# Sums over products as identity passes on TensorE in the run-in

**Profile.** How to read it: one execution, slowest core, us unless ns; L and a number is a source line. 1 busy time by engine, 2 the same in 40 slices (tenths; PEclk the granted TensorE clock), 3 DMA queues, 4 the chain that set the end, 5 groups by cost and what they waited for, 6 DMA issues and landing times.

```text
span 1198.6 us, 21078 instructions
## 1 busy us (share of the span) xinstructions
PE 1110.6 (93%) x6568; PEld 781.5 (65%) x6568; DVE 843.9 (70%) x1647; ACT 850.5 (71%) x2018; POOL 445.5 (37%) x280
## 2 busy tenths in 40 slices
PE   3368899998989989899999999999999999999998
PEld 2245576675756657576677767677776767767665
DVE  7896978969698796975656666565666656565543
ACT  4166777867776786778778687877868787686774
POOL 7784838559384774930202121030211103021100
PEclk8589999999999999999999999999999999999999
DMA  4023322323323323332332333233243233234340
GB/s 123 0 63 71 88 66 68 88 48 83 88 55 76 83 59 76 88 73 60 89 71 61 88 88 70 70 88 73 67 96 88 63 77 88 66 76 97 89 98 9
DMA packets 56597, 88.85 MB, mean 74 GB/s; under 512 B 8552, under 2 KB 15216, under 8 KB 56560
## 3 DMA queue, kind: packets, MB, share of 16 engines
q1 hardware_dynamic: 56560, 88.38, 31.3%
HBM read 3.68 MB, written 2.10 MB: 5 GB/s over the span
## 4 chain that ended last, share of the span: by engine, by line
PE 73%; DVE 15%; issue 5%; ACT 4%; POOL 1%; DVEq 0%; DMA 0%; ACTq 0%; POOLq 0%
PE heads_out L1469 17%; PE turned L1454 14%; PE scores L1446 8%; PE scores L1447 7%; PE side L1482 4%; DVE neg_max L1029 4%; DVE a_s L1081 4%; PE misc L1391 3%; PE misc L1393 3%; PE misc L1392 3%; PE side L1505 3%; DVE s_o L1115 2%; ACT probs L778 2%; PE misc L1418 2%; PE side L1493 1%
## 5 line engine op out<-in xcount | busy, mean ns | idle before, releaser
L1029 DVE TENSOR_REDUCE neg_max<-scores 128x1 f32<-128x512 f32 x512 | 344.0, 681 | 139.1 <-PE scores L1447 139.0
L778 ACT ACTIVATE probs<-scores,neg_max 128x512 f32<-128x512 f32 x512 | 356.6, 697 | 65.1 <-DVE neg_max L1029 63.9
L784 ACT ACTIVATE probs_t<-turned 128x512 f32<-128x512 f32 x512 | 308.2, 602 | 91.4 <-PE turned L1454 89.7
L1454 PE MATMUL turned<-ident,probs 128*128 128x128 f32 x2048 | 311.8, 275 | 27.5 <-ACT probs L778 26.4
L1454 PEld LDWEIGHTS turned<-ident,probs 128*128 128x128 f32 x2048 | 246.9, 141 | 97.2 <-ACT probs L778 50.5
L628 POOL TENSOR_TENSOR scale_w<-gate,recip 128x512 f32<-128x512 f32 x63 | 66.0, 1047 | 542.7 <-DVE recip L1034 422.5
L1446 PE MATMUL scores<-k_lo,q_rows 128*128 128x512 f32 x512 | 257.6, 503 | 1.7 <-DMA k_twice<-k_hi 1.1
L1469 PE MATMUL heads_out<-probs_t,v_sb 128*64 128x512 f32 x1008 | 230.2, 598 | 0.0
L1447 PE MATMUL scores<-k_twice,q_rows 128*128 128x512 f32 x512 | 202.6, 396 | 0.0
L1469 PEld LDWEIGHTS heads_out<-probs_t,v_sb 128*64 128x64 f32 x1008 | 66.8, 136 | 117.7 <-issue 115.8
L1446 PEld LDWEIGHTS scores<-k_lo,q_rows 128*128 128x128 f32 x512 | 97.2, 190 | 64.1 <-issue 55.6
(11 more groups left out here) (194 smaller groups left out, 1516.0 us busy)
## 6 DMA issues: line engine op xcount, KB each, us to landing
q_rows<-q_hi SPq DMA_DIRECT2D x126, 256.0 KB, 3.8
k_twice<-k_hi SPq DMA_DIRECT2D x252, 128.0 KB, 2.8
q_rows<-q_lo SPq DMA_DIRECT2D x126, 128.0 KB, 3.7
out_dram<-x_all SPq DMA_DIRECT2D x7, 256.0 KB, 2.4
x_all<-in_L_attn_a_x_dram SPq DMA_DIRECT2D x2, 256.0 KB, 2.9
probs_t<-in_L_ffn_Wkv_dram SPq DMA_DIRECT2D x1, 512.0 KB
probs_t<-in_L_ffn_Wq_dram SPq DMA_DIRECT2D x1, 256.0 KB
wo<-in_L_ffn_Wo_dram SPq DMA_DIRECT2D x1, 256.0 KB
```

The lines of the kernel that those rows point to most:

```text
L778: nc.scalar.activation(probs[:, u % 4, :], scores[u % 3][:, :], ACT.Exp, bias=neg_max[:, u:u + 1], accum_out=row_sum[:, u:u + 1]).then_inc ...
L784: nc.scalar.activation(probs_t[:, h % 4, :, t * P:(t + 1) * P], turned[u % 2][:, :].rearrange("p (c q) -> p c q", c=NT), ACT.Copy)\
L1029: nc.vector.tensor_reduce(neg_max[:, u:u + 1], scores[u % 3][:, :], AX.X, ALU.max, negate=True)\
L1454: last = nc.tensor.transpose(tile_of(turned[u % 2], c), probs[:, u % 4, c * P:(c + 1) * P], ident[:, :])
```

**Starting point.**

| what | value |
|---|---|
| median of 3 runs | 1200.48 us |
| the profiled execution, its own time | 1200.29 us |
| its span in the profile | 1198.6 us |
| PE (TensorE) busy | 1110.6 us, 93% |
| DVE (VectorE) busy | 843.9 us, 70% |
| ACT (ScalarE) busy | 850.5 us, 71% |
| POOL (GpSimd) busy | 445.5 us, 37% |

**Reference program.**

```python
def attn_a(x, Wq, Wk, Wv, Wfc):                 # x: (8, 512, 128), 16 heads of 8
    Q, K, V = (x @ W.T).reshape(b, s, 16, 8)    # for W in Wq, Wk, Wv
    scores = einsum('bshd,bstd->bsht', Q, K) / sqrt(8)   # over the heads h, t of ONE position s
    attn = softmax(scores, axis=-1)
    out = einsum('bsht,bstd->bshd', attn, V).reshape(b, s, 128)
    return out @ Wfc.T

x = x + attn_a(layernorm(x), ...)
x = x + ffn(layernorm(x), ...)                  # 8 heads of 64, full softmax over 512 positions, top-3 gates
x = x + attn_b(layernorm(x), ...)               # bucketed linear attention
x = x + ffn(layernorm(x), ...)
```

**Patch.** Five of the first job's eight sums are made by TensorE: for every summed index k a matmul with the identity as the stationary operand and the k-th strided slice of the product as the moving one, accumulated in PSUM, so 8 matmuls of 256 columns for a score sum and 16 of 128 columns for a value sum. The results lie in the PSUM bank of the tile's q, k, v, and the softmax and the last normalising product read them there. The products are divided anew: VectorE makes four (scores 0 and 2, values 0 and 3) in two buffers, GpSimd four. The softmax goes tile by tile instead of by pairs of tiles, the normalisation in three parts. On TensorE the q, k, v products of entry 1 come after the first four sums, and on ScalarE their four copies out of PSUM, and the copies of weights beside them, come after both exponentials.

```diff
@@ -137,7 +137,7 @@
         s_ot = sb("s_ot", [P, T])
         s_o = sb("s_o", [P, NT, C])
         a_prod = sb("a_prod", [P, 2, AH * AH * AD])
-        a_own = probs[:, :, :].rearrange("p a t -> p (a t)")
+        a_own = (probs[:, :, :].rearrange("p a t -> p (a t)"), probs_t[:, 1, :, :].rearrange("p a t -> p (a t)"))
         a_s = sb("a_s", [P, NT * AH, AH])
         a_p = sb("a_p", [P, NT * AH, AH])
         a_max = sb("a_max", [P, NT * AH])
...
@@ -332,7 +334,9 @@
             return misc_read(n - 1, ORDER["start" if phase == "first" else "loop"][-1])
 
 
-        OWN_SCORES, OWN_VALUES = (0, 2), (3,)
+        OWN_SCORES, OWN_VALUES = (0, 2), (0, 3)
+
+        TENSOR_SUMS = ((0, 0), (0, 2), (0, 3), (1, 0), (1, 3))
         START_POOL = 2 * NT - len(OWN_SCORES) - len(OWN_VALUES)
 
         def pool_products(m):
@@ -475,6 +479,8 @@
         QKV_BANKS = ((heads_out, scores[2], turned[0], turned[1]), (scores[0], scores[1], misc, side))
         start_max = heads_out[:, 0:NT * AH]
         start_rec = heads_out[:, NT * AH:2 * NT * AH]
+        own_max = heads_out[:, 3 * C:3 * C + NT * AH]
+        own_rec = heads_out[:, 3 * C + NT * AH:4 * C]
         start_ws = misc_bank[:, 0:FH]
 
         def side_qkv_of(m):
@@ -638,7 +644,7 @@
                 a_scores_product(nc.gpsimd, qkv, qkv, prod_of(m, 0, t)).then_inc(a_prod_ready, 1)
 
             def a_values_step(m, t):
-                if t % 2 == 0:
+                if t % 2 == 0 or isinstance(m, int) and m == 0:
                     pool.wait_ge(a_p_ready, m * 2 + (t // 2 + 1))
                 pool.wait_ge(a_prod_used, pool_products(m) + (pool_at(m, 1, t) + 1))
                 a_values_product(nc.gpsimd, side_qkv_of(m)[:, t, :], t, prod_of(m, 1, t)).then_inc(a_prod_ready, 1)
@@ -684,8 +690,8 @@
 
             a_scores_step(0, 1)
             a_scores_step(0, 3)
-            for t in range(NT - 1):
-                a_values_step(0, t)
+            a_values_step(0, 1)
+            a_values_step(0, 2)
             a_scores_step(1, 0)
             a_scores_step(1, 1)
             f_rstd_step(0)
@@ -873,14 +879,14 @@
             nc.scalar.activation(b_w[:, :], scores[1][:, 0:3 * C], ACT.Copy).then_inc(w_copied, 1)
             nc.scalar.activation(b_out[:, :], scores[1][:, 3 * C:4 * C], ACT.Copy).then_inc(w_copied, 1)
             side_xt("start", 1, "a", 1)
-            for t in range(NT):
-                side_qkv("start", 1, "a", 1, t)
             act.wait_ge(ones_done, 2)
             a_exp(0, 0)
             weights_hi()
-            act.wait_ge(a_own_summed, 1)
+            a_exp(0, 1)
+            for t in range(NT):
+                side_qkv("start", 1, "a", 1, t)
+            act.wait_ge(s_qkv_ready, 2 * NT)
             weights_beside()
-            a_exp(0, 1)
             side_ot("start", 0)
             for task in ORDER["start"]:
                 misc_step("start", -1, task)
...
@@ -1058,38 +1064,71 @@
                 dve.wait_ge(s_rstd_ready, side_seq(layer, m) + 1)
                 xn_step(m, s_mv, s_rstd, s_xn, s_xn_ready)
 
-            def own_scores(links, t):
-
-                at = OWN_SCORES.index(t)
-                if at:
-                    dve.wait_ge(a_own_summed, at)
+            def own_scores(t):
+
                 dve.wait_ge(s_qkv_ready, t + 1)
-                links.link(a_scores_product(nc.vector, s_qkv[:, t, :], QKV_BANKS[0][t], a_own[:, :]))
-
-            def own_values(links, t):
+                a_scores_product(nc.vector, s_qkv[:, t, :], QKV_BANKS[0][t], a_own[OWN_SCORES.index(t)])\
+                    .then_inc(own_made, 1)
+
+            def own_values(t):
                 at = OWN_VALUES.index(t)
-                dve.wait_ge(a_own_summed, len(OWN_SCORES) + at)
+                dve.wait_ge(tensor_summed, at + 1)
                 dve.wait_ge(a_p_ready, t // 2 + 1)
-                links.link(a_values_product(nc.vector, QKV_BANKS[0][t], t, a_own[:, :]))
-
-            def a_scores_sum(m, t, half=None, own=False):
+                a_values_product(nc.vector, QKV_BANKS[0][t], t, a_own[at]).then_inc(own_made, 1)
+
+            def own_softmax(links, t, last):
+
+                rows = slice(t * AH, (t + 1) * AH)
+                if (0, t) in TENSOR_SUMS:
+                    dve.wait_ge(tensor_summed, TENSOR_SUMS.index((0, t)) + 1)
+                    if t not in OWN_SCORES:
+                        dve.sem_inc(a_prod_used, 1)
+                    src, top = QKV_BANKS[0][t][:, 0:AH * AH].rearrange("p (h t) -> p h t", h=AH), a_max
+                else:
+                    dve.wait_ge(a_prod_used, 2 + pool_at(0, 0, t) + 1)
+                    src, top = a_s[:, rows, :], own_max
+                links.link(nc.vector.reduce_max(top[:, rows], src, AX.X))
+                ins = nc.vector.tensor_tensor(a_s[:, rows, :], src, top[:, rows].rearrange("p (h o) -> p h o", o=1)
+                                              .to_broadcast([P, AH, AH]), ALU.subtract)
+                if last:
+                    ins.then_inc(a_s_ready, 1)
+
+            def own_normalise():
+
+                dve.wait_ge(a_sum_ready, 2)
+                nc.vector.reciprocal(a_rec[:, :], a_sum[:, :]).then_inc(a_rec_ready, 1)
+                a_values_sum(0, 1)
+                dve.wait_ge(tensor_summed, TENSOR_SUMS.index((1, 0)) + 1)
+                nc.vector.reciprocal(own_rec, a_sum[:, :]).then_inc(own_rec_ready, 1)
+                a_values_sum(0, 2)
+                dve.wait_ge(own_rec_ready, 1)
+                dve.wait_ge(a_prod_used, START_POOL + 2)
+                mid = s_o[:, 1:3, :].rearrange("p t (h d) -> p (t h) d", d=AD)
+                nc.vector.tensor_tensor(mid, mid, own_rec[:, AH:3 * AH].rearrange("p (h o) -> p h o", o=1)
+                                        .to_broadcast([P, 2 * AH, AD]), ALU.mult)
+                dve.wait_ge(a_rec_ready, 1)
+                for t in OWN_VALUES:
+                    dve.wait_ge(tensor_summed, TENSOR_SUMS.index((1, t)) + 1)
+                    ins = nc.vector.tensor_tensor(
+                        s_o[:, t, :].rearrange("p (h d) -> p h d", d=AD),
+                        QKV_BANKS[0][t][:, 0:C].rearrange("p (h d) -> p h d", d=AD),
+                        a_rec[:, t * AH:(t + 1) * AH].rearrange("p (h o) -> p h o", o=1).to_broadcast([P, AH, AD]), ALU.mult)
+                ins.then_inc(s_o_ready, 1)
+
+            def a_scores_sum(m, t, half=None):
 
                 heads = slice(0, AH) if half is None else slice(half * AH // 2, (half + 1) * AH // 2)
-                if not own and half != 1:
+                if half != 1:
                     dve.wait_ge(a_prod_ready, pool_products(m) + (pool_at(m, 0, t) + 1))
-                src = a_own[:, :] if own else prod_of(m, 0, t)
+                src = prod_of(m, 0, t)
                 ins = nc.vector.reduce_sum(a_s[:, t * AH:(t + 1) * AH, :][:, heads, :],
                                            src.rearrange("p (h t d) -> p h t d", h=AH, t=AH)[:, heads, :, :], AX.X)
                 if half != 0:
-                    ins.then_inc(a_own_summed if own else a_prod_used, 1)
+                    ins.then_inc(a_prod_used, 1)
 
             def a_softmax(links, m, g, top=a_max):
 
-                if isinstance(m, int) and m == 0:
-                    dve.wait_ge(a_own_summed, g + 1)
-                    dve.wait_ge(a_prod_used, 2 + g + 1)
-                else:
-                    dve.wait_ge(a_prod_used, pool_products(m) + (2 * g + 2 + 2))
+                dve.wait_ge(a_prod_used, pool_products(m) + (2 * g + 2 + 2))
                 rows = slice(g * 2 * AH, (g + 1) * 2 * AH)
                 links.link(nc.vector.reduce_max(top[:, rows], a_s[:, rows, :], AX.X))
                 nc.vector.tensor_tensor(a_s[:, rows, :], a_s[:, rows, :],
@@ -1106,22 +1145,19 @@
                 dve.wait_ge(a_sum_ready, m * 2 + 2)
                 nc.vector.reciprocal(rec[:, :], a_sum[:, :]).then_inc(a_rec_ready, 1)
 
-            def a_values_sum(m, t, half=None, own=False):
+            def a_values_sum(m, t, half=None):
 
                 heads = slice(0, AH) if half is None else slice(half * AH // 2, (half + 1) * AH // 2)
-                if not own and half != 1:
+                if half != 1:
                     dve.wait_ge(a_prod_ready, pool_products(m) + (pool_at(m, 1, t) + 1))
-                src = a_own[:, :] if own else prod_of(m, 1, t)
+                src = prod_of(m, 1, t)
                 ins = nc.vector.reduce_sum(s_o[:, t, :].rearrange("p (h d) -> p h d", h=AH)[:, heads, :],
                                            src.rearrange("p (h d t) -> p h d t", h=AH, d=AD)[:, heads, :, :], AX.X)
                 if half != 0:
-                    ins.then_inc(a_own_summed if own else a_prod_used, 1)
+                    ins.then_inc(a_prod_used, 1)
 
             def a_normalise(m, rec=a_rec):
                 made = 2 * NT
-                if isinstance(m, int) and m == 0:
-                    made = START_POOL
```

(51 more changed lines are left out.)

**Estimate beforehand.** VectorE was taken to bound the run-in: 7.6 us less work, partly lost to waiting, would end its chain 3.3 us earlier and start the addition 2.9 us earlier, giving 1197.4 us, range 1195.4 to 1199.6.

**After the run.** The kernel now needs 1.0% more time.

| | before | changed |
|---|---|---|
| median | 1200.6 us (4 runs, 1200.19 to 1201.40) | 1212.89 us (4 runs, 1212.07 to 1213.57) |
| ratio to before, 95% interval | | 1.0102 [1.0090, 1.0114] |
| span of the profiled execution | 1198.6 us | 1210.4 us |
| end of the normalising products | 42.02 us | 54.15 us |
| start of the addition that feeds the first feed-forward | 46.04 us | 58.13 us |

The kernel became 12.3 us slower. The addition starts 12.09 us later, the span grew by 11.8 us: all of the loss arises ahead of the addition and is carried to the end.

A forecast was written before the change was run, and what follows sets the result against it.

The forecast's parts named there:

- What bounds the run-in: From its first product at 11.73 us to the normalising product's end at 42.02 us, VectorE was said to be hardly ever idle.
- What the change takes from VectorE: Ahead of the addition: five sums, 11.4 us, leave VectorE and some work is added, about 7.6 us less in all.
- TensorE's pace: For the sums moved to TensorE at full clock: 3.4 us per score sum, 4.2 us for 32 records of 128 columns.
- The queue that was to end its last sum at 37.8 us: TensorE's passes run without a gap from 16.4 us, entry 1's products end at 33.6, the last sum at 37.8 us.
- The way to the other side: TensorE's passes get clock 0.50, sums take 6.8 and 8.4 us, the kernel about 1217 us; chance of slower 0.09.
- That a shift of the addition is carried to the end: All that follows the addition feeding the first feed-forward, begun at 46.04 us before, was expected to shift with it.
- The gain once the passes are fast: The addition feeding the first feed-forward was to start near 43.1 us instead of 46.04, a gain of 2.9 us.
- VectorE's chain from there to the last normalising product: After tile 3's softmax at 27.6 us: exponential, product, two sums and a 0.56 us reciprocal, ending near 38.7 us.
- From there to the addition: After its chain VectorE still has the low weight parts and one sum before the addition, 4.4 us.

**Why the prediction failed.**

The forecast was 1197.4 us, in a range from 1195.4 to 1199.6, with 0.64 on faster. The changed kernel took 1212.89 us against 1200.6 us before, ratio 1.0102 [1.0090, 1.0114].

**The main cause of the slowdown: the identity passes read their moving operand with a step of 8 or 16 f32 elements between columns, and such a pass takes twice the time of a contiguous one.** A record (each f32 matmul leaves two) of 256 columns took 0.46 us instead of 0.216, one of 128 columns 0.22 us instead of 0.112. The five sums, one after the other on TensorE, took 7.3 or 7.0 us each, and VectorE waited 16.8 us for them. With the same work and only the product stored so that each pass reads a contiguous slice, the kernel took 1195.55 us, 0.9957 [0.9941, 0.9974] of before.

- **What bounds the run-in: right.** VectorE was busy 29.7 of the 30.3 us before the change.
- **What the change takes from VectorE, about 7.6 us: right.** From the first product to the normalising ones its work fell from 29.73 to 22.09 us.
- **TensorE's pace, 3.4 us for a score sum and 4.2 us for a value sum: this step failed.** It was taken from matmuls whose moving columns lie side by side, and the step in the slices of the diff was not weighed. The sums took 7.3 and 7.0 us; read from contiguous slices they took 3.45 and 3.57 us, so the pace was right only for an operand without a step. The queue that was to end its last sum at 37.8 us ended it at 53.8 us, and the path went from VectorE to TensorE. The pace alone accounts for that end: from the first pass at 15.03 us, three sums of 7.36 us, one of 7.0, 2.6 us of entry 1's products and the last sum's 7.1 us give 53.8 us.
- **The way to the other side: the size nearly, the mechanism not.** It foresaw passes at half the clock, sums of 6.8 and 8.4 us and about 1217 us. The doubled pace came with a granted clock of 1.00 throughout, so that this way came near the measured 1212.89 us is luck. The clock was the only reason for slow passes that the prediction named, and it gave a slower kernel a chance of 0.09.
- **That a shift of the addition is carried to the end: right.** It came 12.09 us later, and the kernel was 12.3 us slower.
- **The gain once the passes are fast, 2.9 us: too small.** With the products stored so that the passes read contiguous slices, and all work done, it was 5.0 us. The softmax of tile 3 ended at 27.5 us, as added up (27.6), but VectorE's chain from there to the last normalising product took 9.9 us and not 11.1: it ended at 37.45 us and not at 38.7. From there to the addition it took 4.0 us and not 4.4, so the addition started at 41.42 us, 4.6 us earlier than before. The further 0.4 us were not traced. A record of 128 columns took 0.112 us and not the estimated 0.13, but TensorE's last sum was not what VectorE waited for.

In a run whose sums were given different steps between the columns, the jump came between 2 and 4 elements: a record of 256 columns took 0.216 us at a step of 1, 0.227 at 2 and 0.453 at 4, and 0.459 at 8 in the changed kernel. These are measured times; what in the hardware makes the jump, no run shows.

That a reload of the identity for each pass sets the pace was the strongest rival: with the loads kept and the slices made contiguous, so that the sums went over other elements, the kernel took 1195.19 us, so it is out. Contention is out by the trace: in the changed kernel the pace was the same from 30 to 35 us, with the other engines nearly idle, as in the 5 us before, with them at work. Whether matmuls of other data types pay the same for a step was not tried.

**What to carry to other kernels.**

Before a sum is moved to TensorE as identity passes, look at how far apart the columns of each slice lie: here f32 columns 4 or 8 elements apart doubled the record of 256 columns (0.453 and 0.459 us beside 0.216), and 4 or 16 apart that of 128 (groups of 7.41 and 7.16 us beside 3.75), so a pace read from contiguous matmuls did not hold. Let the engine that writes the product put the summed index outermost; on VectorE this cost nothing (2.29 us either way), and on GpSimd 0.3 us in the one product tried (4.88 beside 4.55 us). And when engine time is moved to an engine that runs the pieces one after the other, sum that queue with its own worst pace as well: 7.6 us less on VectorE became 12.3 us more, as the queue on TensorE was longer than what it replaced.

**What the runs showed of the hardware.**

- A matmul of f32 with a moving operand of 256 columns took 0.216 us a record at a step of 1 element, 0.227 at 2, 0.453 at 4 and 0.459 at 8, all at a granted clock of 1.00. Per column and record that is 0.84 ns at a step of 1 against 1.79 ns at 8; with 128 columns it is 0.87 at a step of 1 against 1.71 ns at 16.
- The granted clock told nothing of this loss: it was 1.00 while the passes ran at half of their pace (0.459 us a record beside 0.216), and the engine counted as busy for 42.13 of the 42.50 us from 11.7 to 54.2 us.
- VectorE made a product of 128x2048 in 2.29 us whether one operand was read with a step of 8 or 16 elements or side by side; GpSimd took 4.88 us in the one product with a step of 8 and 4.5 us in those without.
